# PSUM dealt anew in the softmax attention of an eight-stage kernel: four score banks, two transposed-score banks, outputs and maxima in one bank

**Profiler page.** One profiled execution on the slowest core, in us unless ns is written; L12 is line 12 of the kernel. 1 busy time (PEld: TensorE's weight loads), 2 busy tenths in 40 slices (PEclk: granted clock), 3 DMA queues, 4 the chain that ended last, 5 costly groups with the idle time before them and its releaser, 6 DMA issues. The chain is left out here.

```text
span 5137.9 us, 151520 instructions
## 1 busy us (share of the span) xinstructions
PE 3764.6 (73%) x47525; PEld 2568.2 (50%) x47526; DVE 3130.0 (61%) x6112; ACT 2655.6 (52%) x6418; POOL 2190.1 (43%) x3399
## 2 busy tenths in 40 slices
PE   4999647999999999999998634895067558930466
PEld 2445324666666666666666521684045328930353
DVE  3445557888888888888888656222320274424277
ACT  3444425777777778877877520342057402201336
POOL 1333014555555555555554007544634055454111
PEclk9999768999999999999999765998569659965787
DMA  3222014555555555555554110663134201221101
GB/s 99 82 84 84 17 28 130 159 158 160 159 159 159 160 160 159 160 159 159 161 159 144 37 34 1 126 127 76 47 92 129 94 1 55 65 52 33 48 20 33
DMA packets 669072, 509.40 MB, mean 99 GB/s; under 512 B 117200, under 2 KB 598168, under 8 KB 668696
## 3 DMA queue, kind: packets, MB, share of 16 engines
q1 hardware_dynamic: 637560, 468.24, 31.8%
q0 software_dynamic: 17664, 36.21, 3.8%
q10 hardware_dynamic: 13728, 3.49, 0.3%
HBM read 288.62 MB, written 161.52 MB: 88 GB/s over the span
## 5 line engine op out<-in xcount | busy, mean ns | idle before, releaser
L868 DVE TENSOR_REDUCE f_rowmax<-f_ps_s 128x8 f32<-128x1024 f32 x1024 | 1221.9, 1193 | 277.5 <-PE f_ps_s L674 277.5
L798 ACT ACTIVATE f_probs<-f_ps_st 128x512 f32<-128x512 f32 x2048 | 1130.7, 610 | 373.6 <-PE f_ps_st L695 373.6
L255 PE MATMUL pT<-ident,xn 128*128 128x128 f32 x512 | 137.2, 426 | 596.6 <-ACT xn L280 470.6
L715 PE MATMUL f_ps_o<-f_probs,f_vpad 128*32 128x128 f32 x16384 | 557.2, 277 | 2.8 <-issue 2.7
L674 PE MATMUL f_ps_s<-f_kst,f_qbd 48*128 48x128 f16 x8192 | 408.4, 219 | 140.9 <-DVE f_rowmax L868 123.7
L875 DVE RECIPROCAL f_recip<-f_sums 128x128 f32<-128x128 f32 x512 | 483.4, 944 | 15.3 <-DMA f_sums<-f_o_sb 13.8
L715 PEld LDWEIGHTS f_ps_o<-f_probs,f_vpad 128*32 128x32 f32 x16384 | 418.7, 110 | 58.9 <-issue 7.6
L695 PE MATMUL f_ps_st<-f_qbd,f_kst 49*128 49x256 f16 x4096 | 400.1, 273 | 47.0 <-ACT f_probs L798 21.1
L606 POOL TENSOR_TENSOR f_o_norm<-f_o_sb,f_recip 128x128 f32<-128x128 f32 x512 | 233.9, 457 | 435.5 <-DMA f_o_sb<-f_o_sb 319.5
L255 PEld LDWEIGHTS pT<-ident,xn 128*128 128x128 f32 x512 | 92.2, 217 | 640.5 <-DVE xn L231 604.7
L674 PEld LDWEIGHTS f_ps_s<-f_kst,f_qbd 48*128 48x128 f16 x8192 | 249.3, 95 | 312.4 <-DVE f_rowmax L868 270.8
(11 more groups left out here) (330 smaller groups left out, 8529.9 us busy)
## 6 DMA issues: line engine op xcount, KB each, us to landing
f_qbd<-f_q_dram SPq DMA_DIRECT2D x512, 192.0 KB
f_kst<-f_k_dram SPq DMA_DIRECT2D x512, 96.0 KB
f_k_dram<-f_k_half SPq DMA_DIRECT2D x256, 128.0 KB, 2.2
f_q_dram<-f_q_half SPq DMA_DIRECT2D x256, 128.0 KB, 2.1
f_sums<-f_o_sb SPq DMA_DIRECT2D x512, 64.0 KB, 2.0
x_qbd<-x_q_dram SPq DMA_DIRECT2D x128, 192.0 KB
f_k_dram<-f_k_half SPq DMA_DIRECT2D x256, 64.0 KB, 2.3
f_q_dram<-f_q_half SPq DMA_DIRECT2D x256, 64.0 KB, 1.9
```

Source lines behind the costliest of these rows:

```text
L255: mm = pe.transpose(pT[par][:, j * S:(j + 1) * S], xn[keep][:, j, :], core.ident[:, :])
L715: mm = pe.matmul(ps_o[32 * s:32 * s + 32, cols], vpad[par][i][0:NK, c, s, :], probs[n][0:NK, 2 * (c // 2) + s % 2, part:part + S], start=c ...
L798: act.activation(probs[i][0:NK, n, :], ps_st[n % 3][0:NK, :], ACT.Sigmoid if sigmoid else ACT.Exp, scale=scale).then_inc(s_prob, 1)
L868: dve.tensor_reduce(strided(rowmax[i][:, :], 4 * p, [[HEADS, P], [8, 2], [1, 2], [2, 2]]), strided(ps_s[:, :], 0, [[1024, P], [512, 2], [2 ...
```

**Timings so far.**

- median of 3 runs: 5149.21 us
- profiled execution: 5140.25 us, span 5137.9 us
- mean granted TensorE clock: 0.868 of full speed
- PE busy: 3764.6 us (73%)
- DVE (VectorE) busy: 3130.0 us (61%)
- ACT (ScalarE) busy: 2655.6 us (52%)
- POOL (GpSimd) busy: 2190.1 us (43%)

**Task.**

```python
def expert_step(acc, params):                       # f0, for each of 8 experts
    qw, qb_, kw, kb_, vw, vb_, ow, ob_, g = params
    q = (x @ qw.T + qb_).reshape(B, S, H, Dh).transpose(0, 2, 1, 3)
    k = (x @ kw.T + kb_).reshape(B, S, H, Dh).transpose(0, 2, 1, 3)
    v = (x @ vw.T + vb_).reshape(B, S, H, Dh).transpose(0, 2, 1, 3)
    scores = jnp.einsum('bhqd,bhkd->bhqk', q, k) * scale
    p = jax.nn.softmax(scores, axis=-1)
    o = jnp.einsum('bhqk,bhkd->bhqd', p, v)
    o = o.transpose(0, 2, 1, 3).reshape(B, S, E) @ ow.T + ob_
    return (acc + o * g[..., None], None)
...
x = x + jnp.tanh(g_xattn[0]) * _L0_xattn_ref(_layernorm(x, axis=-1), ...)
x = x + jnp.tanh(g_ffn[0]) * _L0_ffn_ref(_layernorm(x, axis=-1), ...)
...
```

**Patch.** In the softmax attentions the scores get four banks, two for each half, and the transposed scores two in place of three; outputs, projected outputs and transposed maxima share one bank. The waits follow: a half of the scores waits only for the maxima of the same half one pass earlier; the second half of `score_t` waits for both exponentials of the first half; the transpose of the maxima and `project_out` wait for `take_o`, `weigh` waits for `update` and for the copy of the maxima. `score(u, 1)` goes ahead of the transpose. In the sigmoid attention (x2) `project_out` goes ahead of `weigh`, and the transposed scores have two banks as well. The maxima are kept in a 16-bit type, and are transposed by a plain matmul with a 16-bit identity. `invert_places` compares and multiplies in fp32, with one matmul per step in place of two; VectorE and GpSimd share the comparisons `at`. Not shown: the making of the fp16 identity, and names.

```diff
@@ -354,8 +356,10 @@
         OW = 2 * S if softmax else S
         o_sb = sb("o_sb", [P, 4, OW])
         if softmax:
-            rowmax = [sb(f"rowmax{i}", [P, HEADS]) for i in range(2)]
-            negmax = sb("negmax", [HEADS, S], BF16 if mask is not None else F16)
+            short = BF16 if mask is not None else F16
+            rowmax = [sb(f"rowmax{i}", [P, HEADS], short) for i in range(2)]
+            negmax = sb("negmax", [HEADS, S], short)
+            ident_short = core.ident_bf if mask is not None else core.ident_half
             sums = [sb(f"sums{i}", [P, 2, S]) for i in range(2)]
             recip = [sb(f"recip{i}", [P, S]) for i in range(2)]
             o_norm = [sb(f"o_norm{i}", [P, S]) for i in range(2)]
...
@@ -369,13 +373,14 @@
         k_dram = nc.dram_tensor(f"{name}_k_dram", (BUFS, TERMS, P, 2 * NK), F16, kind="Internal").ap()
         q_dram = nc.dram_tensor(f"{name}_q_dram", (BUFS, TERMS, P, 2, 2 * S), F16, kind="Internal").ap()
 
-        ps_misc = core.ps(f"{name}_ps_misc", [P, 512], ctx)
         ps_proj = core.ps(f"{name}_ps_proj", [P, 512], ctx)
         ps_po = core.ps(f"{name}_ps_o", [P, 512], ctx)
-        ps_s = core.ps(f"{name}_ps_s", [P, 1024], ctx)
-        ps_st = [core.ps(f"{name}_ps_st{i}", [P, 512], ctx) for i in range(3)]
-        ps_out = ps_misc[:, 0:D]
-        ps_o, ps_mt = ps_po[:, 0:OW], ps_misc[0:HEADS, 2 * S:3 * S]
+        if softmax:
+            ps_s, ps_misc = core.ps(f"{name}_ps_s", [P, 2048], ctx), ps_po[:, 2 * S:4 * S]
+        else:
+            ps_misc = core.ps(f"{name}_ps_misc", [P, 2 * D], ctx)
+        ps_st = [core.ps(f"{name}_ps_st{i}", [P, 512], ctx) for i in range(2)]
+        ps_o, ps_out, ps_mt = ps_po[:, 0:OW], ps_misc[:, 0:D], ps_misc[0:HEADS, D:D + S]
 
         s_const, s_zero, s_clear, s_ones, s_mask = (sem(n) for n in ("const", "zero", "clear", "ones", "mask"))
         s_next, s_next_o, s_wqk, s_wv, s_wo = (sem(n) for n in ("next", "next_o", "wqk", "wv", "wo"))
...
@@ -654,16 +659,16 @@
                 def transpose_maxima(u, i):
 
                     pe.wait_ge(s_max, cnt(s_max, (u + 1) * 2))
-                    pe.wait_ge(s_upd, cnt(s_upd, u - 7))
+                    pe.wait_ge(s_o, cnt(s_o, u - 2))
                     pe.wait_ge(s_neg, cnt(s_neg, u))
-                    pe.transpose(ps_mt, rowmax[i][:, :], ident[:, :]).then_inc(s_mt, 1)
+                    pe.matmul(ps_mt, rowmax[i][:, :], ident_short[:, :], start=True, stop=True).then_inc(s_mt, 1)
 
                 def score(u, p, par, i):
 
-                    pe.wait_ge(s_max, cnt(s_max, u * 2 + p))
+                    pe.wait_ge(s_max, cnt(s_max, u * 2 + p - 1))
                     if mask is not None:
                         for h in range(2):
-                            pe.matmul(ps_s[:, 512 * h:512 * h + 4 * NK], core.ident_bf[:, :],
+                            pe.matmul(ps_s[:, 1024 * p + 512 * h:1024 * p + 512 * h + 4 * NK], core.ident_bf[:, :],
                                       strided(maskneg[:, :], 0, [[NC, P], [0, 4], [1, NC]]), start=True, stop=False,
                                       skip_group_check=True)
                     for c in range(2 * p, 2 * p + 2):
...
@@ -671,7 +676,8 @@
                             col = (2 * half + c % 2) * NK
                             for h in range(2):
                                 rows = slice(TILE * h, TILE * h + KROWS)
-                                mm = pe.matmul(ps_s[:, 512 * h + col:512 * h + col + NK], qbd[par][rows, c, half, i, :],
+                                at = 1024 * p + 512 * h + col
+                                mm = pe.matmul(ps_s[:, at:at + NK], qbd[par][rows, c, half, i, :],
                                                kst[par][rows, c, i, :], start=mask is None, stop=True,
                                                skip_group_check=mask is not None)
                                 if c % 2 == 1 and half == 1:
...
@@ -679,10 +685,10 @@
 
                 def score_t(u, p, par, i):
 
-                    banks = [ps_st[(2 * p + h) % 3][0:NK, :] for h in range(2)]
+                    banks = [ps_st[h][0:NK, :] for h in range(2)]
                     if p == 0 and softmax:
                         pe.wait_ge(s_negd, cnt(s_negd, (u + 1) * 16))
-                    pe.wait_ge(s_prob, cnt(s_prob, u * 4 + p))
+                    pe.wait_ge(s_prob, cnt(s_prob, u * 4 + 2 * p))
                     if mask is not None:
                         for h in range(2):
                             pe.matmul(banks[h], maskneg[:, :],
...
@@ -702,10 +708,14 @@
                             pe.matmul(banks[h], ones_row[:, :], top[:, 2 * p:2 * p + 2, :, :], start=False, stop=True,
                                       skip_group_check=True).then_inc(s_st, 1)
 
-                def weigh(u, pair, par, i, n):
+                def weigh(u, pair, par, i, n, after):
 
                     pe.wait_ge(s_v, cnt(s_v, (pair + 1) * 2))
                     pe.wait_ge(s_o, cnt(s_o, u))
+                    if softmax:
+                        pe.wait_ge(s_upd, cnt(s_upd, u - 4))
+                    if after is not None:
+                        pe.wait_ge(s_neg, cnt(s_neg, after))
                     for c in range(SETS):
                         if c % 2 == 0:
                             pe.wait_ge(s_prob, cnt(s_prob, u * 4 + c + 2))
...
@@ -721,6 +731,8 @@
                     src, ready = (o_norm[i][:, :], s_norm) if softmax else (o_sb[:, n, :], s_o)
                     pe.wait_ge(ready, cnt(ready, u + 1))
                     pe.wait_ge(s_upd, cnt(s_upd, u))
+                    if softmax:
+                        pe.wait_ge(s_o, cnt(s_o, min(u + 5, N) if isinstance(u, int) else u + 5))
                     if after is not None:
                         pe.wait_ge(s_neg, cnt(s_neg, after))
                     pe.matmul(ps_out, src, w_o[:, :], start=True, stop=True).then_inc(s_out, 1)
...
@@ -745,18 +757,20 @@
                         score(u, 0, s.j // 2, i)
                     if not staged and isinstance(s.u, int) and s.u == UNROLL - 1:
                         pe.wait_ge(s_next_o, 16 * SETS)
+                    if live[8] and not softmax:
+                        project_out(u - 8, i, s.j % 4, None)
                     if live[4]:
-                        weigh(u - 4, s.pr - 2, s.buf(4), i, (s.j - 4) % 4)
+                        weigh(u - 4, s.pr - 2, s.buf(4), i, (s.j - 4) % 4, u - 1 if live[2] and softmax else None)
+                    if s.scores and softmax:
+                        score(u, 1, s.j // 2, i)
                     if live[1] and softmax:
                         transpose_maxima(u - 1, 1 - i)
-                    if s.scores and softmax:
-                        score(u, 1, s.j // 2, i)
                     if live[2]:
                         score_t(u - 2, 0, s.buf(2), i)
-                    if live[8]:
+                    if live[8] and softmax:
                         if staged and s.j == 0:
                             pe.wait_ge(s_wo, s.it)
-                        project_out(u - 8, i, s.j % 4, u if live[1] and softmax else None)
+                        project_out(u - 8, i, s.j % 4, u if live[1] else None)
                     if s.scores and not s.odd:
                         if staged and s.j == 0:
                             pe.wait_ge(s_wv, s.it + 1)
...
@@ -795,7 +809,7 @@
                     act.wait_ge(s_st, cnt(s_st, u * 4 + n + 1))
                     if n == 0:
                         act.wait_ge(s_av, cnt(s_av, u - 3))
-                    act.activation(probs[i][0:NK, n, :], ps_st[n % 3][0:NK, :], ACT.Sigmoid if sigmoid else ACT.Exp,
+                    act.activation(probs[i][0:NK, n, :], ps_st[n % 2][0:NK, :], ACT.Sigmoid if sigmoid else ACT.Exp,
                                    scale=scale).then_inc(s_prob, 1)
 
                 def take_o(u, n):
...
@@ -866,7 +880,7 @@
                     if p == 0:
                         dve.wait_ge(s_mt, cnt(s_mt, u - 1))
                     dve.tensor_reduce(strided(rowmax[i][:, :], 4 * p, [[HEADS, P], [8, 2], [1, 2], [2, 2]]),
-                                      strided(ps_s[:, :], 0, [[1024, P], [512, 2], [2 * NK, 2], [NK, 2], [1, NK]]),
+                                      strided(ps_s[:, :], 1024 * p, [[2048, P], [512, 2], [2 * NK, 2], [NK, 2], [1, NK]]),
                                       AX.X, ALU.max).then_inc(s_max, 1)
 
                 def invert(u, done, n, i):
...
@@ -1945,35 +1959,34 @@
...
-    KEEP = 4
+    KEEP = 8
...
-        by_row = [core.sb(f"by_row{i}", [P, P], BF16, ctx) for i in range(KEEP)]
-        by_seq = [core.sb(f"by_seq{i}", [P, P], BF16, ctx) for i in range(KEEP)]
-        at = [core.sb(f"at{i}", [P, blocks], BF16, ctx) for i in range(KEEP)]
...
+        by_low = [core.sb(f"by_low{i}", [P, P], ctx=ctx) for i in range(KEEP)]
+        at = [core.sb(f"at{i}", [P, blocks], ctx=ctx) for i in range(KEEP)]
+        ps = core.ps("ps_place", [P, 512], ctx)
...
```

(76 more changed lines are left out.)

**After the run.** Slower: a run takes 5.8% more time than it did.

The changed kernel took 5445.04 us, the median of 4 runs (5426.31 to 5467.62), against 5149.78 us for the kernel before in the same comparison: ratio 1.0576, 95% interval 1.0528 to 1.0624, so 295 us slower. The profiled execution had a span of 5424.5 us (before 5137.9 us). The granted TensorE clock has no part in it: in f0 it was 0.99 of full speed before and 0.98 after.

What follows compares the result with a forecast made beforehand. The prediction took ScalarE's full queue in the 512 passes of f0 as the bound: 5149 us + 385 us in f0 - 50 us from the table inversion = about 5485 us, range 5280 to 5640 us.

Steps and rivals of the forecast that it cites:

- The shared bank: In f0, the transpose of the maxima must wait until ScalarE has copied the outputs: 0.5 us more per pass.
- the way of the transposed maxima to ScalarE: In f0, the transpose of the maxima with its trip to ScalarE: 0.42 us before, perhaps 0.3 us after.
- Two transposed-score banks: In f0, the second half of the transposed scores waits for both exponentials, 0.54 us later: 0.25 us more per pass.
- The sum: In f0, both added costs together: 0.75 us per pass x 512 passes = 385 us more.
- ScalarE as the one full queue: In f0, ScalarE's queue bounds each 3.93 us pass; VectorE's idle time, 0.50 us per pass, is slack.
- The table inversion: One fp32 matmul per step in place of two, one and a half VectorE operations in place of two: some 50 us back.
- x0 and x2: x0, bound by TensorE, gains perhaps 20 us from the short transpose; x2 loses about as much with its lost bank.
- The range: Whole kernel: 5280 to 5640 us around 5485 us; chance of faster 0.10, within 0.3% 0.03, slower 0.87.

**Why the time came out where it was forecast, and which steps did not hold.**

**The cause.** The changed kernel is 295 us slower because each of the 512 passes of the expert attention f0 grew from 3.93 to 4.69 us, 387 us in all, while the new table inversion gave 84 us back. The prediction said 385 us for f0. What grew is one loop: from ScalarE's copy of the outputs to its copy of the maxima, the exponentials, the second half of the transposed scores on TensorE, the weighing, and the next copy of the outputs. In one slot of the changed kernel these steps follow one another without room, 0.78 + 0.98 + 1.14 + 0.55 + 1.15 = 4.60 us. The bank that outputs, projected outputs and maxima now share put 0.52 us into the first step, and the two transposed-score banks one more exponential, 0.54 us, into the third. Before, the same steps make some 3.55 us (an estimate from 1.26 us between the copy of the outputs and the exponentials, one exponential in place of two, and the other steps as now), so the loop had some 0.4 us of room in a pass of 3.93 us, and of the 1.06 us added 0.76 us came out.

**The shared bank, right.** The prediction said that the copy of the maxima would have to follow the whole copy of the outputs and a trip over TensorE, 0.5 us more per pass. The trace shows 0.78 us between the starts of the two copies in place of 0.26. On a kernel with the banks of before and the new inversion (5061 us, f0 2057 us), the shared bank alone brought f0 to 2282 us, 0.44 us more per pass, and the kernel to 5305 us. One of its terms was right by luck: for the way of the transposed maxima to ScalarE it started from the 0.42 us of before and took 0.3, but before, ScalarE was still at its copy of the outputs in that time, so the 0.42 us were no measure of the way; where ScalarE waits for it, in the changed kernel, it takes 0.35 us. The Trainium skill's page "PSUM — Partial Sum Buffer", section "PSUM bank collisions raise a hardware error", says to guard PSUM by bank and quadrant and not by address; the 16 rows of the maxima lie in a quadrant that the outputs use too, so the wait is in keeping with that rule. No run here shows what would happen without it.

**Two transposed-score banks, right, the size in part by luck.** The prediction said that the second half of the transposed scores, and the weighing behind it, would start one exponential later, 0.54 us, and put this at 0.25 us per pass without working that out from the 0.54. On the same kernel, this part alone brought f0 to 2177 us, 0.23 us more per pass, and the kernel to 5219 us; the rest of the 0.54 us went into the room that the loop had. On top of the shared bank it cost 170 us, 0.33 us per pass.

**The sum, right by a little luck.** The two parts alone add 345 us to f0, both together 395 us. By the estimate above, the room of some 0.4 us is there once: with two transposed-score banks alone it hides a part of the exponential, with both parts it is used up. With the shared bank alone another limit came first: ScalarE waited for the weighing only 8.9 us in 274 passes, so its own queue, with the trip over TensorE in it, was full; in the changed kernel it waits 48.5 us in 256 passes. No run tries how the 50 us split.

**ScalarE as the one full queue, wrong.** The prediction took the 0.5 us of VectorE's idle time per pass for slack, and ScalarE's queue, with the 0.52 us in which it issues a DMA, for the one bound. ScalarE's queue did have little room: beside the time of the DMA issue it stood idle 9.2 and 9.7 us before its two copies in 305 passes. But it was not the only limit. With 0.29 us of further ScalarE work per pass (0.20 us from its start to the next instruction's) f0 grew by 43 us of 147, and with 0.39 us of further VectorE work by 107 us of 196. The passes alternate between those in which ScalarE copies values, 3.75 us, and those with queries and keys, 4.13 us. The VectorE work came out whole in the first kind (4.23 us) and not at all in the second (4.07 us), so VectorE's idle time is no slack in every second pass; what bounds the other passes is not shown. The forecast held all the same, because the two parts of the change make the loop of the first paragraph longer than whatever bounded a pass before, and VectorE's idle time grew to 1.27 us. With the two costs in and only two score banks, f0 took 2452.1 us, with four 2448.0 us: the new score banks brought nothing where the time is spent.

**The table inversion, mis-sized.** The prediction priced it by VectorE, 50 us. GpSimd bounded it: its 256 comparisons filled 99.0 of 101.5 us in f1 and 77.1 of 79.4 us in f2. Halving them took the two inversions to 49.2 and 47.7 us, 84 us less together.

**x0 and x2, wrong in sign, and small.** For x0 20 us of gain were forecast from the short transpose, and 7 us more came. The short transpose brought nothing: with it and the old banks three kernels took 478.0, 485.0 and 486.3 us in x0, against 477.8 before. The 7 us are within that scatter, which goes with the granted clock (1.00 at 477.8 and 478.0 us, 0.97 to 0.98 at 485.0 and 486.3, 0.96 in the changed kernel). The shared bank and the two transposed-score banks alone took x0 to 506.0 and 508.4 us, and a kernel with both took 529.1 us; the four score banks and the later transpose brought that to 484.9. For x2 a loss of about 20 us was forecast for the lost bank. That loss is there, though smaller: two kernels with two transposed-score banks took 290.0 and 291.2 us in x2, five with three 273.2 to 284.3 us. But 17 us were gained: the place of `project_out` ahead of the weighing, which the prediction left out, is worth up to 32 us (290.0 to 257.9, at a granted clock of 0.88 and 0.91).

**The range.** The time, 5445 us, lies 40 us below the predicted 5485: the inversion (34 us) and x2 (some 37 us against the forecast) make up more than that, x0 takes 27 us of it back.

**What to carry to other kernels.**

When PSUM banks are dealt anew, list for every pair of tiles that come to share a bank which engine must have read the one before another may write the other, and walk round that loop with the times of the trace: here it put an engine's trip to TensorE and back, 0.5 us, into a pass that no single engine had bounded. A bank that an engine waits for is worth only what the next longest loop leaves; adding a little work to one engine shows in one run how much of its time is on the path, if the work is counted from its start to the next instruction's and unlike passes are kept apart. And a stage of three engines is priced by the one without idle time, not by the one whose instructions change most visibly.

**What the runs showed of the hardware that was not expected.**

GpSimd took 792 ns for a comparison of 128 x 160 numbers with 16-bit tiles and 743 ns with fp32 tiles (657 and 728 ns at 128 x 136), VectorE 296 and 314 ns for the same two in fp32, so handing it half of them more than paid for the wider type. VectorE's compare-and-multiply of 128 x 128 took 337 ns with fp32 tiles, and with 16-bit ones 367 ns in the same form and 290 ns with a constant as the factor: the narrow type brought it little here. The transpose of the maxima fell from 0.28 to 0.22 us with 16-bit operands, which alone left f0 as it was. One and the same VectorE operation on 128 x 128 numbers took 0.54 and 0.23 us on average in turn, in the two kinds of pass of f0; why is not shown.
